# First x tile of a pair-interaction MLP: four k-tiles in half passes and twelve in 512 columns, another load order, pair matrix in portions on VectorE

### Which function is being tuned?

```python
def _batchnorm(h, g, beta):
    m = jnp.mean(h, axis=0)
    v = jnp.var(h, axis=0)
    return g * (h - m) * jax.lax.rsqrt(v + EPS) + beta
# x: (2048, 32, 64) f32; W1: (2048, 1024); W2: (1024, 512); W3: (512, 64); Wc: (64 + 496, 1)
_IU, _JU = np.triu_indices(N_FEAT, k=1)
gram = jnp.einsum('bnd,bmd->bnm', x, x)
pairs = gram[:, _IU, _JU]
flat = x.reshape(x.shape[0], -1)
h = _batchnorm(jax.nn.relu(flat @ W1 + b1), g1, beta1)
h = _batchnorm(jax.nn.relu(h @ W2 + b2), g2, beta2)
hof = h @ W3 + b3
inter = jnp.concatenate([hof, pairs], axis=1)
return inter @ Wc + bc
```

### Which lines change?

The 16 half passes of the first tile become: k-tiles 0 to 3 for columns 0 to 255, k-tiles 0 to 3 for columns 256 to 511, then k-tiles 4 to 15 for all 512 columns. The tile counts as one tile in the semaphores, instead of two. x comes in parts of four k-tiles, the first of them in two column halves, from both queues (SyncE's and ScalarE's); ScalarE's queue issues three quarters of the first half and then its share of the second at once. The next x tile is loaded in a left and a right half of its features. The pair matrix is filled by 16 operations of VectorE on two rows each, four at a time between k-tiles, in place of 31 operations of GpSimd; its sum and its spread have k-tiles of their own. The warm-up matmuls go from 22 to 15.

```diff
-WARM_UP = 22
+WARM_UP = 15
-C_AT = KT - 6
-X_PART1_AT = 3
-X_PART2_AT = 8
-PAR_AT = 5
-WC_AT = 8
+HALF_K = HL_SLOTS
+PARTS = tuple((k, k + 4) for k in range(0, KT, 4))
+W_WITH = {4: (5,), 5: (6,), 6: (7,), 7: (8,), 8: (9,), 9: (10,), 10: (11, 12), 11: (13,), 12: (14, 15)}
+TURN_WITH = {4: (6,), 5: (7,), 6: (8,), 7: (9,), 8: (10,), 9: (11,), 10: (12, 13), 11: (14,), 12: (15,)}
+FILL_WITH = {5: range(0, 8, 2), 6: range(8, 16, 2), 7: range(16, 24, 2), 8: range(24, NF - 1, 2)}
+C_SUM_AT, C_SPREAD_AT = 9, 10
+C_TURN_AT = KT - 4
+PAR_AT = KT - 7
+LAST_PART_AT, X1_LEFT_AT, X1_RIGHT_AT = 5, 8, 13
-PARTS = ((0, 4), (4, 8), (8, KT))
...
 @block.sync
             load_w1(0, 0)
-            load_part(sp, 0, 0, (0, 1))
-            for k in range(1, X_PART1_AT):
+            load_part(sp, 0, (1,))
+            for k in range(1, HALF_K):
                 load_w1(0, k)
-            load_part(sp, 0, 1, (0, 1))
-            for k in range(X_PART1_AT, X_PART2_AT):
+            load_part(sp, 1, (0, 1))
+            load_w1(0, HALF_K)
+            load_part(sp, 2, (0, 1))
+            for k in range(HALF_K + 1, 2 * HALF_K):
                 load_w1(0, k)
-            load_part(sp, 0, 2, (0, 1))
-            for k in range(X_PART2_AT, KT):
-                load_w1(0, k)
-                if k == WC_AT:
-                    sp.dma_start(wc_pairs, ...).then_inc(c_loaded, 16)
-            for part in range(len(PARTS)):
-                load_part(sp, 1, part, (0, 1))
...
-            reload_x(sp, 1, 1, (0, 1), x_first, HALVES[0])
+            sp.dma_start(wc_pairs, ...).then_inc(c_loaded, 16)
+            for piece in range(3, len(PARTS) + 1):
+                load_part(sp, piece, (0, 1))
+                for k in range(*PARTS[piece - 1]):
+                    load_w1(0, k)
+                if piece == 3:
+                    load_parameters()
+            sp.wait_ge(w_hi, TILES)
+            sp.wait_ge(turned, KT // 2)
+            load_x(sp, 1, (0, 1), x_left, LEFT)
             load_w1(1, 0)
             load_w1(1, 1)
-            sp.wait_ge(turned, KT + KT // 2)
-            load_x(sp, 1, (0, 1), x_left, HALVES[1], LEFT)
-            sp.wait_ge(turned, 2 * KT)
-            load_x(sp, 1, (0, 1), x_loaded, HALVES[1], RIGHT)
+            sp.wait_ge(turned, KT)
+            load_x(sp, 1, (0, 1), x_loaded, RIGHT)
...
 @block.scalar
-            load_part(act, 0, 0, (2, 3))
+            load_part(act, 0, (0, 2, 3))
+            load_part(act, 1, (2, 3))
...
-            for k in range(KT):
-                hi_of_w1(0, k)
-                ...
-                hi_of_x(0, k, True, slice(0, HB), first=True)
-            reload_x(act, 1, 1, (2, 3), x_first, HALVES[0])
-            for k in range(KT):
-                hi_of_x(1, k, True, slice(HB, NT))
-                ...
-            for k in range(W_AHEAD):
-                hi_of_w1(1, k)
+            hi_of_w1(0, 0)
+            for k in range(HALF_K):
+                hi_of_half(0, k, turned_a, x_hi_a)
+                if k + 1 < HALF_K:
+                    hi_of_w1(0, k + 1)
+                if k == 1:
+                    load_part(act, 2, (2, 3))
+            for k in range(HALF_K):
+                hi_of_half(1, k, turned, x_hi)
+                if k == HALF_K - 2:
+                    hi_of_w1(0, HALF_K)
+            load_part(act, 3, (2, 3))
+            for k in range(HALF_K, KT):
+                hi_of_x(0, k, True)
+                for w in W_WITH.get(k, ()):
+                    hi_of_w1(0, w)
+                ...
+                if k >= KT - 3:
+                    hi_of_w1(1, k - KT + 3)
+            act.wait_ge(c_built, 2)
+            act.copy(c_hl[:, 0, :], ...).then_inc(c_split, 1)
+            hi_of_w1(1, W_AHEAD - 1)
...
 @block.tensor
-            tile1(0, cols=slice(0, HB), weights=0, reuse_banks=False)
-            tile1(1, cols=slice(HB, NT), reuse_banks=False, turn_constants=True)
-            tile1(2, pairs=0, weights=1)
+            half_tile(COLS[0], x_hi_a, x_lo_a, pe_steps_a, True, weights=0)
+            half_tile(COLS[1], x_hi, x_lo, pe_steps, False)
+            tile1(0, weights=0, k_from=HALF_K, turn_constants=True)
+            tile1(1, pairs=0, weights=1)
...
 @block.vector
+            def fill_c(rows):
+                if rows.start == 0:
+                    dve.wait_ge(pool_set, 8)
+                    dve.wait_ge(c_loaded, 16)
+                for i in rows:
+                    ...
+                    dve.tensor_tensor(where, wc_pairs[:, at:at + two * n]..., mask, ALU.mult).then_inc(c_rows, 1)
-            def first_half():
-                turn(0, 0, True, 0, False)
-                turn(0, 1, True, 0, False)
-                for k in range(KT):
-                    lo_of_x(0, k, True, slice(0, HB), True)
-                    if k + 2 < KT:
-                        turn(0, k + 2, True, 0, False)
-                    else:
-                        turn(1, k + 2 - KT, True, 1, False)
-            def second_half():
-                ...
+            def first_tile():
+                turn_first(0, 0)
+                turn_first(1, 0)
+                for k in range(HALF_K):
+                    lo_of_half(0, k, x_hi_a, x_lo_a)
+                    turn_first((k + 2) % HALF_K, (k + 2) // HALF_K)
+                for k in range(HALF_K):
+                    lo_of_half(1, k, x_hi, x_lo)
+                    if k + 2 < HALF_K:
+                        turn_first(k + 2, 1)
+                turn_first(HALF_K)
+                turn_first(HALF_K + 1)
+                for k in range(HALF_K, KT):
+                    lo_of_x(0, k, True)
+                    for kk in TURN_WITH.get(k, ()):
+                        turn_first(kk)
+                    if k in FILL_WITH:
+                        fill_c(FILL_WITH[k])
+                    if k == C_SUM_AT:
+                        sum_c()
+                    if k == C_SPREAD_AT:
+                        spread_c()
+                    if k == PAR_AT + HL_SLOTS:
+                        dve.wait_ge(par_turned, 1)
+                        dve.tensor_copy(par[:, :], ps_par).then_inc(par_ready, 1)
+                add_transpose_of_c()
+                lo_of_c()
+                dve.wait_ge(x_left, 64)
+                turn(1, 0, True)
```

More of the change, by code:

```diff
@@ L156, in build @@
         ps_right = ps[7][:, 0:HB]
-        x_part = [[sem(f"x_part{h}{i}") for i in range(len(PARTS))] for h in range(2)]
-        x_first = sem("x_first")
+        x_part = [sem(f"x_part{i}") for i in range(len(PARTS) + 1)]
         x_left = sem("x_left")
@@ L270, in load_w1, with load_parameters @@
                 sp.dma_start(w_stage(w, k), w1_rows(w, k)).then_inc(w_loaded[k], 16)
+            def load_parameters():
+                for i, v in enumerate((b1, g1, beta1)):
+                    sp.dma_start(par_rows[i * K2:(i + 1) * K2, :],
+                                 v.rearrange("(m p) -> m p", p=P)).then_inc(par_loaded, 16)
+                for i, v in enumerate((b2, g2, beta2)):
+                    sp.dma_start(par_rows[3 * K2 + i * M2:3 * K2 + (i + 1) * M2, :],
+                                 v.rearrange("(m p) -> m p", p=P)).then_inc(par_loaded, 16)
@@ L304, in _ @@
             sp.wait_ge(c_split, 2)
+            sp.wait_ge(par_turned, 1)
             for k in range(TILES, KT):
                 load_w1(1, k)
-            reload_x(sp, TILES - 1, TILES - 2, (0, 1))
-            reload_x(sp, TILES, TILES - 1, (0, 1))
+            with sp.Fori(2, TILES) as n:
+                reload_x(sp, n, n, (0, 1))
             reload_x(sp, V_B, 0, (0, 1))
@@ L343, in _ @@
             pool.memset(row(setup[:, 2:TILES, :]), 0.0).then_inc(pool_set, 1)
[L345 to L354, removed]
+            pool.memset(c_raw[:, :], 0.0).then_inc(pool_set, 1)
             def lo_of_w1(w, k):
@@ L400, in hi_of_w1, with hi_of_half, hi_of_x @@
                 act.copy(w_hl[:, k, 0, :], w_stage(w, k)).then_inc(w_hi, 1)
-            def hi_of_x(v, k, many, cols=slice(0, NT), first=False):
+            def hi_of_half(half, k, ready, done):
+                act.wait_ge(ready, k + 1)
+                act.copy(x_hl[:, k, 0, COLS[half]], turned_slot(True, k)[:, COLS[half]]).then_inc(done, 1)
+            def hi_of_x(v, k, many):
                 act.wait_ge(turned, v * KT + k + 1)
-                if not (first and k < HL_SLOTS):
-                    act.wait_ge(pe_steps, v * KT + k - HL_SLOTS + 1)
-                act.copy(x_hl[:, k % HL_SLOTS, 0, cols], turned_slot(many, k)[:, cols]).then_inc(x_hi, 1)
+                act.wait_ge(pe_steps, v * KT + k - HL_SLOTS + 1)
+                act.copy(x_hl[:, k % HL_SLOTS, 0, :], turned_slot(many, k)).then_inc(x_hi, 1)
             def relu1(s, v, n):
@@ L485, in _ @@
                 if k == HL_SLOTS - 1:
[L486 to L487 removed]
+                    relu1(0, 1, 0)
+                hi_of_x(1, k, True)
                 if k and k + W_LEAD < KT:
@@ L541, in three, with half_tile, tile1 @@
```

(103 more changed lines are left out.)

121 lines of the change are left out of this document (56 added, 65 removed).

### Where does the old version spend its time?

How to read it: one execution, slowest core, us unless ns; L and a number is a source line. 1 busy time by engine, 2 the same in 40 slices (tenths; PEclk the granted TensorE clock), 3 DMA queues, 4 the chain that set the end, 5 groups by cost and what they waited for, 6 DMA issues and landing times.

```text
span 490.7 us, 7366 instructions
## 1 busy us (share of the span) xinstructions
PE 483.3 (98%) x2360; PEld 405.1 (83%) x2360; DVE 346.8 (71%) x592; ACT 167.7 (34%) x291; POOL 168.6 (34%) x154
## 2 busy tenths in 40 slices
PE   8899999999999999999999999999999999999996
PEld 8899888888888888888888888888888888888885
DVE  3896898799858986799879825843785574642576
ACT  4652733232222312353324222322433372342321
POOL 5895699954433444577970000000000000000000
PEclk9999999999999999999999999999999999999999
DMA  8999727700690049623940193078013000000000
GB/s 219 323 270 275 220 78 170 186 0 1 131 214 0 0 89 266 180 71 86 259 80 1 48 236 60 0 151 191 0 29 143 16 1 1 0 0 0 1 1 2
DMA packets 31636, 49.06 MB, mean 100 GB/s; under 512 B 2764, under 2 KB 11128, under 8 KB 31608
## 3 DMA queue, kind: packets, MB, share of 16 engines
q1 hardware_dynamic: 20368, 31.94, 25.8%
q10 hardware_dynamic: 11240, 16.78, 14.7%
HBM read 48.70 MB, written 0.01 MB: 99 GB/s over the span
## 4 chain that ended last, share of the span: by engine, by line
PE 92%; DMA 2%; DVE 2%; SPq 2%; issue 1%; ACT 0%; DVEq 0%; ACTq 0%
PE ps L539 29%; PE ps L540 29%; PE ps L541 28%; PE ps L565 3%; PE ps L566 3%; DMA h<-in_L_rec_W_dram 2%; SPq L270 1%; DVE x_hl L723 1%; SPq L247 1%; DVE sum_in L942 0%; PE ps L617 0%; DVE st L884 0%; ACT x_raw L525 0%; PE ps L651 0%; PE ps L656 0%
## 5 line engine op out<-in xcount | busy, mean ns | idle before, releaser
L539 PE MATMUL ps<-x_hl,w_hl 128*128 128x512 f32 (+1 forms) x576 | 212.3, 369 | 2.6 <-DVE x_hl L723 2.2
L540 PE MATMUL ps<-x_hl,w_hl 128*128 128x512 f32 (+1 forms) x576 | 211.7, 368 | 0.0
L541 PE MATMUL ps<-x_hl,w_hl 128*128 128x512 f32 (+1 forms) x576 | 210.8, 366 | 0.0
L539 PEld LDWEIGHTS ps<-x_hl,w_hl 128*128 128x128 f32 x576 | 108.4, 188 | 22.9 <-ACT x_hl L406 2.4
L541 PEld LDWEIGHTS ps<-x_hl,w_hl 128*128 128x128 f32 x576 | 108.6, 188 | 18.6
L540 PEld LDWEIGHTS ps<-x_hl,w_hl 128*128 128x128 f32 x576 | 108.5, 188 | 17.5
L406 ACT CAST x_hl<-xT 128x512 fp32r<-128x512 f32 (+1 forms) x96 | 55.9, 585 | 152.1 <-PE ps L541 81.0
L723 DVE TENSOR_TENSOR x_hl<-xT,x_hl 128x512 fp32r<-128x512 f32 (+1 forms) x96 | 70.2, 733 | 49.1 <-ACT x_hl L406 46.7
L362 POOL TENSOR_TENSOR w_hl<-h,w_hl 128x512 fp32r<-128x512 f32 x48 | 68.6, 1442 | 17.3 <-ACT w_hl L400 15.7
L723 DVE TENSOR_TENSOR x_hl<-h,x_hl 128x512 fp32r<-128x512 f32 (+1 forms) x48 | 40.8, 852 | 30.5 <-ACT x_hl L406 27.9
L368 POOL TENSOR_TENSOR xT<-xT,x_hl 128x512 f32<-128x512 f32 x32 | 44.0, 1375 | 37.8 <-DVE x_hl L723 36.6
(11 more groups left out here) (103 smaller groups left out, 353.3 us busy)
## 6 DMA issues: line engine op xcount, KB each, us to landing
h<-in_L_rec_W_dram SPq DMA_DIRECT2D x48, 256.0 KB, 6.6
x_raw<-in_r_x_dram SPq DMA_DIRECT2D x12, 1024.0 KB, 10.0
x_raw<-in_r_x_dram ACTq DMA_DIRECT2D x12, 1024.0 KB, 15.9
x_raw<-in_r_x_dram SPq DMA_DIRECT2D x8, 256.0 KB, 9.4
x_raw<-in_r_x_dram ACTq DMA_DIRECT2D x8, 256.0 KB, 10.4
x_raw<-in_L_rec_W_dram SPq DMA_DIRECT2D x1, 2048.0 KB, 9.1
x_raw<-in_r_x_dram ACTq DMA_DIRECT2D x8, 128.0 KB, 7.3
x_raw<-in_r_x_dram SPq DMA_DIRECT2D x8, 128.0 KB, 9.3
```

Source lines behind the costliest of these rows:

```text
L539: pe.matmul(acc, w_hi_ap, x_hi_ap, start=start, stop=False)
L540: pe.matmul(acc, w_hi_ap, x_lo_ap, start=False, stop=False)
L541: return pe.matmul(acc, w_lo_ap, x_hi_ap, start=False, stop=stop)
```

### How fast was the old version?

| what | value |
|---|---|
| time, median of 3 runs | 491.83 us (491.0 to 492.29) |
| the profiled execution: its time, its span | 492.41 us, 490.7 us |
| TensorE busy | 483.3 us, 98% of the span |
| VectorE busy | 346.8 us, 71% |
| ScalarE busy | 167.7 us, 34% |
| GpSimd busy | 168.6 us, 34% |
| mean granted TensorE clock | 0.998 of full speed |
| chain of waits: share of TensorE | 92% |
| transpose of x, 512 columns, VectorE (L712) | 688 ns each |
| low part of x, 512 columns, VectorE (L723, from `xT`) | 733 ns each |
| low part of W1, one k-tile, GpSimd (L362) | 1442 ns each |
| reduction of the pair matrix, VectorE (L674) | 2037 ns, once |

### What happened to the run time?

The kernel now needs 1.9% more time.

The changed kernel took 502.27 us (median of 4 runs, 501.05 to 502.47), the kernel before 491.46 us beside it: a ratio of 1.019, 95% interval 1.017 to 1.022. The forecast was 488.9 us, a gain of 2.9 us; it lost 10.8. The profiled execution took 502.32 us, with a span of 500.6 us (490.7 before).

What follows compares the result with a forecast made beforehand. The prediction took TensorE to bound the kernel where the change acts; 1.3 (whole columns) + 0.9 (doubled lead) + 0.7 (fewer stalls) = 2.9 us off, 491.8 to 488.9 us, range 487.4 to 490.9.

Steps and rivals of the forecast that it cites:

- TensorE bounds the kernel where the change acts, and every gap goes straight into the end time: First tile onward: TensorE runs matmuls at a fixed pace, with no later slack to catch up; basis for 2.9 us gain.
- later stages are unchanged: Stages after those the change touches: claimed to stay as they were, with no term in the sum.
- 1.3 us from twelve k-tiles in whole columns: First tile: 144 matmuls at 0.231 us replace 288 at 0.120 us, 33.3 for 34.6 us, 1.3 us off.
- 0.7 us from fewer stalls: First pass: of stalls of 0.88 and 0.32 us, the later goes and the earlier stays in part, 0.7 us off.
- the 0.88 us stall: First pass of the kernel before: TensorE's earlier stall, put down to late weights and expected to stay in part.
- With k-tiles of 2.8 us the lead doubles, 0.9 us off at the tile's end: End of first tile: longer k-tiles double four buffers' lead, shortening the 1.09 us wait before the next tile, 0.9 us off.
- The new order asks for 512 KB in 2.8 us: First tile's loads: replaces 256 KB weights and 128 KB x every 1.4 us; supports 0.7 us from fewer stalls.
- The pair matrix fits into the buffers' lead: First tile: VectorE, needing about 1.4 us per 2.8 us k-tile, takes the pair matrix and a 2 us reduction within the lead.
- The strongest rival: Kernel start: shorter warm-up idles TensorE about 2 us, halving clock some 4 us; second weights 1 us later; 492.5 us; slower 0.08.
- The prediction's 0.73 us: VectorE's subtraction time in each 2.8 us k-tile, beside 0.69 us for the transpose, about 1.4 us together.

### Why was the prediction wrong?

**The main cause.** The kernel lost 10.8 us (491.5 to 502.3 us) because the x tile after the first began 7.2 us later (65.16 for 57.92 us in the traces) and its first twelve matmuls then came every 0.43 instead of every 0.23 us, 2.4 us more. It began late because its data came late, x and the weights queued behind it: VectorE first transposed the next x tile at 59.37 us, for 52.70 before, and TensorE started 5.8 us after that. The x tile has one buffer. The order before freed one half of it early (all transposes of columns 0 to 255 were done in the first pass) and the rest by 40.0 us, with two transposes to each half k-tile, so that only 1 MB of the next tile was left to issue at about 41 us. The new order makes one transpose of 512 columns per k-tile and ends with the 16th at 46.06 us; then 2 MB were left to issue, and two k-tiles of weights behind them; ScalarE could round the first of these at 57.26 us, and the work ahead of VectorE's transpose stood behind that rounding. From 44 to 47 us the transfers stood nearly still (85, 18 and 16 GB/s, for 277, 248 and 210 before).

**"TensorE bounds the kernel where the change acts, and every gap goes straight into the end time": the step that failed.** It took the busy share for the limit, and with "later stages are unchanged" it put the next tile's loads at nothing, though the change itself moved them. TensorE was busy 98% of the span before, but the next tile could not begin before x had landed, been transposed and split; in the trace of before that path ended only 1 us behind TensorE's own work. With the next weights loaded ahead of the x half and ScalarE's x part issued earlier (both loads moved, from here on), TensorE started the last matmul of its first tile at 53.37 us, 3.5 us earlier than before (56.83), and the next tile still began 3.1 us later. That kernel took 499.4 us, a ratio of 1.017 (1.012 to 1.021). When in addition all but a sixteenth of the right x half was left out, 1.97 MB, it took 492.6 us, a ratio of 1.0005 (0.998 to 1.003): in the kernel with both loads moved the loss hangs on that half of x.

**"1.3 us from twelve k-tiles in whole columns, 0.7 us from fewer stalls": not in the changed kernel, and where it was gained it was lost again.** The changed kernel's first tile ran from 8.41 to 59.7 us, 51.3 us, since a new hole of 3.92 us and slow matmuls behind it stood against the gain. With both loads moved, the first tile ran from 7.61 to 53.6 us, 46.0 us for the 48.9 us (8.04 to 56.95) of before. These 2.9 us are more than the 2.0 forecast for that stretch. They came back as waiting at its end, a hole of 7.23 us. The prediction also read the 0.88 us stall of the kernel before as late weights. Its trace shows VectorE, on whose low part of x TensorE waited, held up by x just before:

```profile
12.58 0.45 DVE L708 STREAM_TRANSPOSE xT<-x_raw 128x256 f32<-128x256 f32 x1 [1.44 <-DMA x_raw<-in_r_x_dram]
12.95 0.73 DVE L723 TENSOR_TENSOR x_hl<-xT,x_hl 128x256 fp32r<-128x256 f32 x1
```

**"With k-tiles of 2.8 us the lead doubles, 0.9 us off at the tile's end": the sign was wrong.** Four buffers of lead help only if there is data to fill them. In the changed kernel ScalarE stood 6.92 us at the next weights' k-tile 2, issued behind 2 MB of x, and the pair matrix's rounding, the next x and the relu that frees the PSUM banks all stood behind it in ScalarE's program. Moving two weight loads ahead of the x half took the kernel from a ratio of 1.019 to 1.010 (497.1 us) and this hole from 5.26 to 1.19 us. With both loads moved, the relu put behind the first rounding instead of the third took it from 1.017 to 1.006 (495.5 us): TensorE then began 2.3 us after VectorE's first transpose of the tile instead of 5.8.

**"The new order asks for 512 KB in 2.8 us": averages hid a late part.** The prediction compared rates and did not follow a single part. ScalarE's half of x part 2 (k-tiles 4 to 7) was issued at 9.3 us, behind ScalarE's waits for x (until 7.45 us) and for the third k-tile of weights (until 9.31), and VectorE could transpose it at 22.62 us: a hole of 3.92 us ahead of k-tile 4. Issued at about 5 us it was there in time: with both loads moved VectorE transposed it at 16.57 us, without idling before. The 16th transpose, on which the right half of the next x waits, then came at 40.9 us instead of 45.8 (with the two weight loads ahead of that half in both). The Trainium skill, "DMA: Bandwidth & Descriptors", section "Rules for kernel authors", says that two transfers to disjoint partition halves share the same engines, whether issued from one queue or from two. The trace of the changed kernel agrees: from 9.3 to 10.2 us SyncE's queue had 1.24 of the 16 engines' time and ScalarE's none, from 15 to 16 us they had 0.25 and 0.89, and the sum hardly changed. SyncE's half of the part landed 9.2 us after its issue, ScalarE's 12.1 us.

**"The pair matrix fits into the buffers' lead": not quite.** VectorE had no pause from 25 to 45 us (busy 5.00, 5.00, 4.97 and 4.96 us of each five), and the filling took 6.0 us of that. Leaving it out brought the next tile's start forward by 1.3 us (63.84 for 65.16 us) and the time, of a single run, to 500.9 us. The cost lay not in a missing low part of x, as the prediction checked, but in the transposes that it delayed, on which the loads wait.

**The strongest rival had the right kind of cost in the wrong place.** It put a fall of the clock behind the shorter warm-up, after 2 us of idle TensorE, and 1 us of delay of the second weights. TensorE did stand 1.54 us there, at full granted clock afterwards, and ScalarE rounded the second weights at 7.76 us without a wait for them. Its 492.5 us is not the sum of its terms either: 488.9 us with 1 us of delay and with 2 us (half the clock for 4 us) gives 491.9 us, with 4 us lost 493.9. The clock fell behind the later holes, of 3.92 and 5.26 us, and cost about 1.6 us (eight matmuls at 0.43 us) and 2.4 us. The Trainium skill, "TensorE: Matmul & The Clock Gate", section "HAM oscillation — how this bites in real kernels", describes such a case: the wait for the data of the next k-tile re-throttles TensorE, and that k-tile starts cold. The traces agree with 0.43 us per 512-column matmul behind the 5.26 us hole, for 0.23 us elsewhere; behind the 3.92 us hole the slow matmuls came only after some 1.5 us.

**What stays open.** With both loads moved and 1.97 MB of x left out the kernel only equals the one before. In the profiled execution 2.87 us of hole were left, behind ScalarE's rounding of the next weights and the relu's place. Freeing the buffer as early as before, with all data loaded, was not tried, so its share next to the order of the loads is argued from the traces and not shown; nor is it known whether the full 3 us can be had that way. By 40 us the changed kernel's transfers had moved 10.06 MB for 11.03 before, at the same busy share; with both loads moved, in packets as small, it was 10.91 MB. Why, and what it cost, is open too. The share of the first hole in the time is also known only roughly: closing it gave 0.6% (1.019 to 1.014) with the later loads as they were, and nothing (1.010 to 1.017, if anything a loss) with them moved.

### What carries over to other kernels?

Before counting time saved on the busiest engine, follow the next stage's data back: when is its buffer free, when is its load issued, what stands ahead of it in the queue, when does it land. If that path ends within a microsecond or two of the engine's own work, as here, time saved on the engine can turn into waiting. An order that frees the buffer later can cost most of its delay: without the filling of the pair matrix the loads were issued 1.9 us earlier and the next tile began 1.3 us earlier. Where a load waits for a buffer to come free, put the loads that wait for nothing ahead of it, and keep work that frees another engine's banks ahead of work that waits for the load.

### What did the runs show of the hardware?

The granted clock fell to its lower level (1.2 of 2.4 GHz; 512-column matmuls every 0.43 us) behind holes in TensorE's work of 2.87, 3.34, 3.91, 3.92, 4.27, 4.31, 5.26, 5.97 and 7.23 us, and did not behind holes of 0.81, 1.02, 1.19, 1.32, 1.54, 1.85 and 2.35 us. Behind the 3.92 us hole the first matmuls still came every 0.23 us and the slow ones began some 1.5 us after its end; behind the 3.34 us hole they began 1.3 us after it. The rows behind the 3.92 us hole:

```profile
24.81 0.47 PE ps L550
25.27 0.23 PE ps L551
25.50 0.24 PE ps L552
25.74 0.23 PE ps L550
26.20 0.35 PE ps L552
26.55 0.43 PE ps L550
```

These are rows of the chain of waits of the changed kernel (start us, us, engine, tile, line).

VectorE's subtractions were slower when they began while GpSimd worked, its transposes were not (0.70 us at 20.35, while it worked, and two in 1.29 us at 36.82, when it stood still): in the kernel with both loads moved, the subtraction of 512 columns took 1.24 us at 19.19, inside GpSimd's 4.25 us from 18.59, and 0.68 us at 23.08, when GpSimd stood still. The prediction's 0.73 us was a mean over the whole kernel, where GpSimd works part of the time.

```profile
19.19 1.24 DVE L769 TENSOR_TENSOR x_hl<-xT,x_hl 128x512 fp32r<-128x512 f32 x1
...
23.08 0.68 DVE L769 TENSOR_TENSOR x_hl<-xT,x_hl 128x512 fp32r<-128x512 f32 x1
```

Issuing a load costs the issuing engine a varying time. In the changed kernel SyncE needed 3.76 us for the two loads of the left x half at 27.27 us, ScalarE 0.86 us for its two at 31.57, both while the transfers were busy. At 46.09 us each needed 1.96 us for the two of the right half, while the transfers stood nearly still, and ScalarE's next rounding began only at 48.15. With both loads moved the same pairs took 0.85 and 0.93 us at 41.63, while the transfers were busy. How full the transfers are does not explain this; what does stays open.

Two of the variants also spread more from run to run: 490.7 to 495.8 us with both loads moved and 1.97 MB of x left out, and 492.1 to 497.2 us with both loads moved and the relu earlier (ten runs each), for 491.3 to 494.1 us of the kernel before (nineteen runs). The changed kernel itself did not (501.05 to 502.47 us in four).
